# Transposing the probabilities on TensorE instead of VectorE, with PV moved behind the k projection

## The diff under test

VectorE's transposes are gone. In every step but the first TensorE transposes the four probability tiles of the block before into `ps_pt`, right behind the q projection, and ScalarE copies the bank to `probs_t` ahead of the step's exponentials. The k projection stands ahead of PV, where it stood behind it. On TensorE, ScalarE and VectorE the loop over groups is written out for all 16 groups; the other two engines keep theirs. The copy waits until the PV before has read `probs_t`, and the transposes until the copy before has read `ps_pt`.

```diff
--- before.py
+++ after.py
@@ -192,7 +192,6 @@
         exp_done = sem("exp_done")
         inv_done = sem("inv_done")
         probs_ready = sem("probs_ready")
-        probs_turned = sem("probs_turned")
         pt_done = sem("pt_done")
         pt_copied = sem("pt_copied")
         pv_done = sem("pv_done")
@@ -505,8 +504,8 @@
                         split_hi(kind, group, wp)
                     if isinstance(g, int) and g == G - 2 and j > 0:
                         ffn_split_hi(j)
-                    if last and j > 0:
-                        probs_out(j)
+                    if not isinstance(s, int) or s > 0:
+                        probs_out(s)
                     act.wait_ge(max_done, s + 1)
                     for i in range(HALF):
                         e = nc.scalar.activation(probs[:, j % 2, i, :], probs[:, j % 2, i, :], ACT.Exp,
@@ -527,6 +526,8 @@
             def probs_out(n):
 
                 act.wait_ge(pt_done, n)
+                if n > 1:
+                    act.wait_ge(pv_done, n - 1)
                 copy(probs_t[:, :], ps_pt[:, :]).then_inc(pt_copied, 1)
 
             def at_high(s, j):
@@ -536,8 +537,9 @@
                 act.wait_ge(pv_done, s)
                 copy(at_hi[:, jj % 2, TOK * (jj // 2):TOK * (jj // 2 + 1)], ps_pv[:, :]).then_inc(at_hi_done, 1)
 
-            per_group(act, step)
-            probs_out(NB)
+            for g in range(G):
+                step(g, g % 2)
+            probs_out(BLOCKS)
             at_high(BLOCKS, 0)
 
             def yt_high(b):
@@ -680,17 +682,6 @@
                 dve.wait_ge(at_hi_done, s)
                 sub(at_lo[:, jj % 2, ts], ps_pv[:, :], at_hi[:, jj % 2, ts]).then_inc(at_lo_done, 1)
 
-            def turn_probs(s, pr):
-
-                dve.wait_ge(probs_ready, s + 1)
-                if not isinstance(s, int) or s > 0:
-                    dve.wait_ge(pv_done, s)
-                to = probs_t[:, :].rearrange("p (b q) -> p b q", b=HALF)
-                for q in range(0, P, SQUARE):
-                    for k in range(0, P, SQUARE):
-                        t = nc.vector.transpose(to[k:k + SQUARE, :, q:q + SQUARE], pr[q:q + SQUARE, :, k:k + SQUARE])
-                t.then_inc(probs_turned, 1)
-
             def step(g, p):
                 later = not isinstance(g, int) or g > 0
                 last = isinstance(g, int) and g == G - 1
@@ -729,12 +720,11 @@
                     n.then_inc(probs_ready, 1)
                     if later or j > 0:
                         at_low(s, j)
-                    if not last:
-                        turn_probs(s, pr)
                     if isinstance(g, int) and g == 0 and j == NB - 1:
                         dve.wait_ge(resid_done, B)
 
-            per_group(dve, step)
+            for g in range(G):
+                step(g, g % 2)
 
             def normalise(b):
 
@@ -920,8 +910,8 @@
             def turn_probs(s, j):
 
                 pe.wait_ge(probs_ready, s)
-                if s > BLOCKS - NB + 1:
-                    pe.wait_ge(pt_copied, s - 1 - (BLOCKS - NB))
+                if s > 1:
+                    pe.wait_ge(pt_copied, s - 1)
                 for i in range(HALF):
                     m = pe.transpose(ps_pt[:, P * i:P * (i + 1)], probs[:, (j - 1) % 2, i, :], ident[:, :])
                 m.then_inc(pt_done, 1)
@@ -930,10 +920,7 @@
 
                 jj = (j - 1) % NB
                 vp = p if j > 0 else 1 - p
-                if isinstance(s, int) and s > BLOCKS - NB:
-                    pe.wait_ge(pt_copied, s - (BLOCKS - NB))
-                else:
-                    pe.wait_ge(probs_turned, s)
+                pe.wait_ge(pt_copied, s)
                 pe.wait_ge(v_ready, s - jj + 1 + 2 * (jj // 2))
                 if not isinstance(s, int) or s > 1:
                     pe.wait_ge(at_lo_done, s - 1)
@@ -975,20 +962,21 @@
                         scores(s, j)
                     if not last:
                         q_block(s + NB, j, g + 2)
-                    if last and j > 0:
+                    if s > 0:
                         turn_probs(s, j)
                     if last:
                         output_pair(s - 3, j, p, g + 1, True)
+                    else:
+                        k_block(s + NB, j)
                     if not first or j > 0:
                         probs_v(s, j, p)
-                    if not last:
-                        k_block(s + NB, j)
                     if v_of_slot(j, g):
                         v_block(*v_of_slot(j, g), p if last else 1 - p, g + 2)
                     if not last and (not first or j == 3):
                         output_pair(s - 3, j, p, g + 1)
 
-            per_group(pe, step)
+            for g in range(G):
+                step(g, g % 2)
             turn_probs(BLOCKS, 0)
             output_pair(BLOCKS - 3, 0, 0, last=True, tiles=(0,))
             probs_v(BLOCKS, 0, 0)
```

## The computation

```python
x = x + xattn(layernorm(x), ctx, mask, ...)        # x, ctx: (8, 128, 512)
x = x + ffn(layernorm(x), ...)

def xattn(hidden, kv, mask, position_bias, ln_weight, w_q, w_k, w_v, w_out):
    x = rmsnorm(hidden, ln_weight)
    h_q, h_k, h_v = (x @ w_q.T), (kv @ w_k.T), (kv @ w_v.T)   # 32 heads of 128
    score = einsum('bqhd,bkhd->bhqk', h_q, h_k) + position_bias
    score = softmax(where(mask, score, -inf))
    attn = einsum('bhqk,bkhd->bqhd', score, h_v)
    return hidden + attn @ w_out.T
```

## Baseline

| | before |
|---|---|
| measured time, median of 2 | 911.46 us |
| span of the profiled execution | 911.0 us |
| TensorE matmul busy | 896.1 us (98%) |
| VectorE busy | 720.9 us (79%) |
| of that the 960 transposes of L691 | 290.2 us, 302 ns each |
| ScalarE busy | 345.4 us (38%) |
| GpSimd busy | 106.1 us (12%) |
| mean granted TensorE clock | 0.998 |

### One profiled run, no edit

How to read it: one execution, slowest core, us unless ns; L and a number is a source line. 1 busy time by engine, 2 the same in 40 slices (tenths; PEclk the granted TensorE clock), 3 DMA queues, 4 the chain that set the end, 5 groups by cost and what they waited for, 6 DMA issues and landing times.

```text
span 911.0 us, 14655 instructions
## 1 busy us (share of the span) xinstructions
PE 896.1 (98%) x5264; PEld 792.9 (87%) x5264; DVE 720.9 (79%) x1826; ACT 345.4 (38%) x905; POOL 106.1 (12%) x97
## 2 busy tenths in 40 slices
PE   6989999999999999999999999999999999999998
PEld 5879888888888888888888888888888888888997
DVE  5899877877787778877787778777887778797764
ACT  4444433333343434343333334343434333434222
POOL 1251110111001110111011100111011101110221
PEclk9999999999999999999999999999999999999999
DMA  8212111110111011110111011101111111010001
GB/s 294 93 49 74 38 38 47 53 47 23 52 46 52 25 50 46 52 35 34 52 46 52 23 52 46 52 24 45 52 46 39 36 53 47 26 53 5 12 35 47
DMA packets 20238, 45.36 MB, mean 50 GB/s; under 512 B 2288, under 2 KB 4464, under 8 KB 19952
## 3 DMA queue, kind: packets, MB, share of 16 engines
q1 hardware_dynamic: 20208, 44.97, 15.1%
HBM read 42.86 MB, written 2.10 MB: 49 GB/s over the span
## 4 chain that ended last, share of the span: by engine, by line
PE 90%; DVE 6%; issue 2%; DMA 1%; POOL 0%; ACT 0%; SPq 0%; POOLq 0%
PE ps_v L828 6%; PE ps_v L827 6%; PE ps_v L826 6%; PE ps_o L826 6%; PE ps_pv L941 6%; PE ps_q L827 6%; PE ps_q L826 6%; PE ps_k L827 6%; PE ps_k L826 6%; PE ps_q L828 6%; PE ps_k L828 6%; PE ps_o L827 6%; PE ps_o L828 6%; PE ps_s L895 6%; DVE probs_t L691 1%
## 5 line engine op out<-in xcount | busy, mean ns | idle before, releaser
L691 DVE STREAM_TRANSPOSE probs_t<-probs 32x128 f32<-32x128 f32 x960 | 290.2, 302 | 12.3
L512 ACT ACTIVATE probs<-probs,neg_max 128x128 f32<-128x128 f32 x256 | 99.8, 391 | 220.0 <-DVE neg_max L706 220.0
L342 POOL TENSOR_TENSOR bias_mask<-bias_sb,mask_neg 128x512 f32<-128x512 f32 x64 | 75.8, 1186 | 692.1 <-DVE probs L703 692.1
L826 PE MATMUL ps_v<-wv_hi,c_hi 128*128 128x256 f32 x512 | 145.6, 284 | 1.5 <-DVE wv_lo L573 1.5
L703 DVE TENSOR_TENSOR probs<-ps_s,bias_mask 128x512 f32<-128x512 f32 x64 | 44.3, 692 | 129.4 <-PE ps_s L895 129.2
L828 PE MATMUL ps_v<-wv_hi,c_lo 128*128 128x256 f32 x512 | 145.6, 284 | 0.0
L827 PE MATMUL ps_v<-wv_lo,c_hi 128*128 128x256 f32 x512 | 145.5, 284 | 0.0
L826 PE MATMUL ps_q<-x_hi,wqk_hi 128*128 128x512 f32 x252 | 103.4, 410 | 0.4 <-DVE wqk_lo L573 0.4
L826 PE MATMUL ps_k<-c_hi,wqk_hi 128*128 128x512 f32 x252 | 103.2, 410 | 0.0
L826 PEld LDWEIGHTS ps_v<-wv_hi,c_hi 128*128 128x128 f32 x512 | 98.8, 193 | 4.2 <-DVE wv_lo L573 1.9
L827 PEld LDWEIGHTS ps_v<-wv_lo,c_hi 128*128 128x128 f32 x512 | 98.8, 193 | 2.3
(11 more groups left out here) (158 smaller groups left out, 1521.1 us busy)
## 6 DMA issues: line engine op xcount, KB each, us to landing
raw<-wk SPq DMA_DIRECT2D x32, 256.0 KB, 2.9
raw<-wv SPq DMA_DIRECT2D x16, 512.0 KB, 3.3
raw<-wq SPq DMA_DIRECT2D x32, 256.0 KB, 2.6
raw<-wo SPq DMA_DIRECT2D x16, 512.0 KB, 3.4
resid<-x SPq DMA_DIRECT2D x2, 1024.0 KB, 10.6
bias_sb<-bias SPq DMA_DIRECT2D x16, 128.0 KB, 3.2
out<-resid SPq DMA_DIRECT2D x8, 256.0 KB, 2.0
v_sb<-ctx_t SPq DMA_DIRECT2D x4, 256.0 KB, 3.9
```

The source lines that it names most:

```text
L342: nc.gpsimd.tensor_tensor(bias_mask[:, j % 2], one, mask_neg[:, HALF * half:HALF * (half + 1), :], ALU.add).then_inc(bm_ready, 1)
L512: e = nc.scalar.activation(probs[:, j % 2, i, :], probs[:, j % 2, i, :], ACT.Exp, bias=neg_max[:, j % 2, i:i + 1], accum_out=row_sum[:, j ...
L691: t = nc.vector.transpose(to[k:k + SQUARE, :, q:q + SQUARE], pr[q:q + SQUARE, :, k:k + SQUARE])
L826: pe.matmul(o, lh, rh, start=(n == 0), stop=False)
```

## Measured

Run time went up by 2.5%.

The changed kernel took 935.16 us (median of two, 935.15 to 935.18), where the kernel before took 911.46 us: 23.7 us more, ratio 1.0253 with a 95% interval of 1.0231 to 1.0275.

What follows compares the result with a forecast made beforehand. The prediction took TensorE's full queue alone to bound the kernel: 911.5 us plus 27 us for transposes in 60 steps, less 3 us of waits coming back, gives 935.5 us, range 928 to 943.

Steps and rivals of the forecast that it cites:

- VectorE's work is free and TensorE's is not: Mid-kernel steps: only TensorE, busy all 52.00 us, sets the time; removing some 5 us of VectorE transposes per step gains nothing.
- A set of transposes priced at 0.36 us in the queue plus 0.09 us of start-up for the next matmul: Four TensorE transposes before the k projection, in each of 60 steps: about 0.45 us per step, 27 us in all.
- PV's 0.09 us: Start-up of the projection matmul behind PV: transposes take PV's place before k, and PV adds 0.09 us before v.
- 3 us would come back from PV's waits for VectorE: At the ends of the loop: the 2.9 us that PV waited for VectorE's transposes comes back.
- The way to a lower time that the prediction named: Turns cost only 0.36 us (21.6 us in all), 5 us of TensorE's late waits vanish: 928 us; within 2%: chance 0.14.
- no new wait forms: Within a step: ScalarE's copy is done at 4.8 us, PV starts about 7 us; probabilities are ready before the next transposes.
- the written-out loop might cost instruction fetch: Unrolling all groups might add instruction-fetch gaps; no size given, it only lifts the upper end of the range.

## Review

### Why the prediction was right, and which of its terms were off

The forecast was 935.5 us, and 935.16 us was measured. The mechanism was right; that the total came so close is partly luck, as two terms were too small and offset each other (1.3 us more in the steps, 1.6 us more coming back). The main cause of the 23.7 us is the time that the added transposes take in TensorE's queue, which was full before (52.00 us busy in a stretch of 52) and is full after. Only the number of transposes per block moved the time in proportion:

| TensorE transposes per block | step | time |
|---|---|---|
| none: PV moved, VectorE transposes | 12.860 us | 908.52 us |
| 1 (three of four left out) | 13.010 us | 913.85 us |
| 4 (the change) | 13.344 us | 935.16 us |
| 8 | 13.770 us | 961.44 us |

The kernels with one and with eight were executed once each. From 1 to 4 transposes a step grows by 0.334 us, from 4 to 8 by 0.426 us: 0.11 us for each. The time with one is 21.3 us below the time with four.

**That VectorE's work is free and TensorE's is not: right.** VectorE lost 275 us of work without shortening a step. With its transposes put back beside TensorE's (into a spare buffer) the step stayed at 13.343 us and the kernel took 936.07 us; what VectorE's work cost was one step of the last group, 6.12 us in place of 4.98.

**A set of transposes priced at 0.36 us in the queue plus 0.09 us of start-up for the next matmul: the sum right, its parts misread.** A step grew by 0.471 us, against 0.45 forecast; over 60 steps that is 28.3 us against 27. But the 0.09 us is better read as a part of the transposes' own time than as a price of switching. With one transpose the recorded gap to the k projection is 0.03 us, with four 0.36, with eight 0.79, and the k matmul behind has the same 0.08 us extra each time. Gap and extra together are 0.11, 0.44 and 0.87 us: 0.11 us per transpose. So the last transpose of a set is recorded with 0.03 us only, and the missing 0.08 us of its 0.11 stands behind the next matmul. PV shows the same: eight records hold 0.81 us, with the 0.08 us behind them 0.11 us each. Taken as 0.36 alone, a set would have been under-priced by a fifth; that is also why, in the main, doubling the transposes cost 26.3 us where 23 were expected. The forecast let the transposes inherit PV's 0.09 us and gave the v projection one of its own. The run in which nothing but PV's place was changed, to behind the k projection, shows this booking: the 0.08 us went from k to v, and the step stayed (12.860 against 12.873 us). A remainder of about 0.04 us per step (13.344 less 12.860 less four times 0.11) isn't explained.

**That 3 us would come back from PV's waits for VectorE: right in kind, too small, and in part by another route than the unloading of VectorE.** From 60 steps of 0.471 us to the measured 23.7 us, 4.6 us came back. The traces place it. From the first scores to the end the kernel before takes 862.5 us and the kernel after 886.4, so 23.9 us more where the steps alone give 28.3: 4.3 us came back there, all of it where TensorE had been late because of VectorE.

- In the first group PV had stood idle for 1.95 us for VectorE's transposes, and does so no longer. With what PV loses besides after idle time, the group's second step gave back 2.2 us: it took 12.40 us and takes 10.64, where the third went from 10.16 to 10.64.
- From the last step of the fifteenth group on, PV had come late three times: 3.92, 4.72 and 4.58 us behind the scores, where 3.63 (middle steps) and 4.11 us (the last group's step without a wait) are the undisturbed distances. That is 1.85 us, only 0.93 of it listed as a wait; in the lengths of these steps it is 2.1 us.

The two listed waits in TensorE's timeline of the kernel before:

```profile
64.18 1.16 PE L941 MATMUL ps_pv<-probs_t,v_sb 128*128 128x128 f32 x8 [1.95 <-DVE probs_t L691]
...
814.10 1.16 PE L941 MATMUL ps_pv<-probs_t,v_sb 128*128 128x128 f32 x8 [0.93 <-DVE probs_t L691]
```

Ahead of the first scores the two traces differ by another 1.6 us, lost by the kernel before to a halved granted clock. That is chance: between 12 and 20 us the mean granted clock was 0.79 there, 1.00 in the same kernel with its loop written out, and 0.81 in the one with PV moved, and their code is the same up to that point. The kernel before ranged from 910.5 to 912.4 us in its two timed runs.

The early 2.2 us come from PV's new place: with the move alone, and VectorE still transposing, the early wait was gone, the late one was 1.3 us, and the kernel took 908.52 us, 4.1 us less than the kernel before beside it. Of these 4.1 us the traces show 3.0 from the first scores on, 2.3 of them in the first group and 0.7 in steps shorter by 0.013 us. The late 2.1 us did not come back by the move. About half of them, 0.9 us in the times and 1.1 in the step concerned, is the relief of VectorE: the difference to the run with both engines' transposes. The other half came back in that run as well, where VectorE was as busy as before but PV no longer waited for its transposes.

The way to a lower time that the prediction named (0.36 us for a set and 5 us back, 928 us in all) failed on the price: nearly that much came back, but a set cost 0.44 us.

**That no new wait forms: right.** ScalarE's copy ended 4.87 us into the step and PV started at 6.84 (forecast 4.8 and about 7), and the exponentials began 2.2 us later in the step than before without making TensorE wait. The place behind the k projection is what makes this so. With PV put directly behind the transposes it waited 0.69 us for the copy in each of 59 steps, and the kernel took 990.24 us (one execution), 55 us more than the changed kernel. So the change holds a gain (the move) and a loss (the transposes), and the transposes need the move.

**That the written-out loop might cost instruction fetch: it did not.** With the loop written out and nothing else changed the kernel took 911.87 us against 912.63 us, step 12.872 us.

The Trainium skill, "TensorE: Matmul & The Clock Gate", Part 4: PE-mode transpose, puts a 128x128 bf16 transpose at about 275 ns in one kernel's context, mostly access latency. This trace has the same duration for float32 (272 ns, mean of 256), but the time moved by 0.11 us per transpose, since neighbours overlap. The Trainium skill, "Perfetto Trace Analysis", section Identifying the Most-Contended Engine, warns that matmul busy time is no good measure of how close a kernel is to its roofline, because matmuls are pipelined. Nor is it the price of a set here: four transposes show 0.60 us busy and cost 0.44.

### What to carry to other kernels

Where one engine is busy without a gap, price a piece of work by the distance between starts, from the last matmul ahead of it to the second one behind it: part of the cost of short matmuls is recorded in their follower. Moving work from an engine with slack to the full one costs its whole queue time, however elegant the instruction; 5 us of VectorE work per step were cheaper than 0.44 us of TensorE's. A reorder bundled with such a change deserves a run of its own: here it was worth 3 us by itself in the traces (4 us in the times), hidden under the loss.

### What was unexpected of the hardware

- Four transposes hold the recorded queue for 0.36 us, but four more cost 0.43 us, and one alone shows 0.03; the difference is booked on the next matmul (0.31 us in place of 0.23).
- PV's short matmuls take 0.1 us longer when they start after idle time (0.92 against 0.81 us), so a wait costs more than its listed idle time.
- Sixteen 302 ns VectorE transposes per step, running beside TensorE's projections and reading the probabilities that TensorE turns some 3 us later, did not lengthen the step: 13.343 against 13.344 us.
